# Field sums of the last group in two parts by batches, with copies of the last chunks moved from ScalarE to VectorE

### What does this kernel compute?

```python
e = jnp.stack([tbl_f[ids[:, f]] for f in range(39)], axis=1)      # 512 x 39 x 32
conv1 = jnp.einsum('bid,bjd,ijk->bkd', e, e, W1)                  # 128 outputs
hidden1, final1 = conv1[:, :64, :], conv1[:, 64:, :]
conv2 = jnp.einsum('bid,bjd,ijk->bkd', e, hidden1, W2)            # 128 outputs
z = jnp.sum(jnp.concatenate([final1, conv2], axis=1), axis=2)     # 512 x 192
h = jnp.concatenate([z, dense_ctx], axis=1)
h = jnp.maximum(h @ W_top1 + b_top1, 0.0)                         # 512
h = jnp.maximum(h @ W_top2 + b_top2, 0.0)                         # 256
y = h @ W_top3
```

### What does the change do?

The bounds of the groups move one chunk earlier: the last group has 224 batches instead of 200, the steps of the first two groups start one chunk earlier. Of the last group's field sums, those of the first 168 batches run apart: the two halves of `sum_conv2` before and after chunk 20's Gram, `sum_fin1` after chunk 21's. The other 56 batches follow after the last copies. VectorE copies the turned fields of chunks 20 and 21, and the `gram_x` part of chunks 19 to 21 instead of 20 and 21.

```diff
--- before.py
+++ after.py
@@ -54,13 +54,16 @@
 XG_SLOTS = 8
 Z_SLOTS = 9
 
-GROUP_CHUNKS = [0, 6, 13, CHUNKS]
+GROUP_CHUNKS = [0, 5, 12, CHUNKS]
 GROUPS = [(B0[a], B0[b]) for a, b in zip(GROUP_CHUNKS, GROUP_CHUNKS[1:])]
 G_MAX = max(b1 - b0 for b0, b1 in GROUPS)
-FIRST_STEP = [8, 15]
+FIRST_STEP = [7, 14]
 STEPS = 7
 TAIL = len(GROUPS) - 1
-BY_BOTH = CHUNKS - 2
+
+BY_BOTH = CHUNKS - 3
+
+X_BY_DVE = CHUNKS - 2
 
 
 def batch_of(c, r, n):
@@ -300,22 +303,18 @@
                                    xdiag[:, c % 2, q, :], start=True, stop=True)
                 mm.then_inc(gram_done, 1)
 
-            def sum_conv2(g, i0, i1):
-                b0, b1 = GROUPS[g]
+            def sum_conv2(b0, b1, at, i0, i1):
                 for i in range(i0, i1):
-                    mm = pe.matmul(ps_f[:, 0, 0:b1 - b0], w_c2[:, i, :], gram_g[:, i, b0:b1],
+                    mm = pe.matmul(ps_f[:, 0, at:at + b1 - b0], w_c2[:, i, :], gram_g[:, i, b0:b1],
                                    start=(i == 0), stop=(i == F2 - 1))
-                if i1 == F2:
-                    mm.then_inc(conv2_done, 1)
-
-            def sum_fin1(g, i0, i1):
-                b0, b1 = GROUPS[g]
-                for i in range(i0, i1):
+                return mm
+
+            def sum_fin1(b0, b1, at):
+                for i in range(F2):
                     s = i % 2
-                    mm = pe.matmul(ps_f[s * J:(s + 1) * J, 1, 0:b1 - b0], w_f1[:, i, :], gram_x[:, i, b0:b1],
+                    mm = pe.matmul(ps_f[s * J:(s + 1) * J, 1, at:at + b1 - b0], w_f1[:, i, :], gram_x[:, i, b0:b1],
                                    start=(i < 2), stop=(i >= F2 - 2))
-                if i1 == F2:
-                    mm.then_inc(fin1_done, 1)
+                return mm
 
             def top1_tile(g, m, bank):
                 b0, b1 = GROUPS[g]
@@ -340,10 +339,12 @@
                     pe.wait_ge(g_copied, BANK0[GROUP_CHUNKS[g + 1]])
                     if g > 0:
                         pe.wait_ge(y_copied, g)
-                if step in (0, 1):
-                    sum_conv2(g, 10 * step, 10 * (step + 1))
+                if step == 0:
+                    sum_conv2(*GROUPS[g], 0, 0, F2 // 2)
+                if step == 1:
+                    sum_conv2(*GROUPS[g], 0, F2 // 2, F2).then_inc(conv2_done, 1)
                 if step == 2:
-                    sum_fin1(g, 0, F2)
+                    sum_fin1(*GROUPS[g], 0).then_inc(fin1_done, 1)
                 if step in (3, 4):
                     for m in (2 * (step - 3), 2 * (step - 3) + 1):
                         if m == 0:
@@ -377,17 +378,23 @@
                 for g in range(TAIL):
                     if 0 <= c - FIRST_STEP[g] < STEPS:
                         finish_step(g, c - FIRST_STEP[g])
+            b0, b1 = GROUPS[TAIL]
+            early = B0[BY_BOTH]
+            pe.wait_ge(y_copied, TAIL)
+            pe.wait_ge(g_copied, BANK0[BY_BOTH])
+            sum_conv2(b0, early, 0, 0, F2 // 2)
+            turn_h(LAST)
             turn_x(LAST)
             for k in range(BANKS[LAST - 1]):
                 gram(LAST - 1, k)
-            turn_h(LAST)
+            sum_conv2(b0, early, 0, F2 // 2, F2)
             for k in range(BANKS[LAST]):
                 gram(LAST, k)
-            pe.wait_ge(y_copied, TAIL)
+            sum_fin1(b0, early, 0)
             pe.wait_ge(g_copied, BANK0[CHUNKS])
-            sum_conv2(TAIL, 0, F2)
+            sum_conv2(early, b1, early - b0, 0, F2).then_inc(conv2_done, 1)
             pe.wait_ge(gx_copied, BANK0[CHUNKS] - BANK0[BY_BOTH])
-            sum_fin1(TAIL, 0, F2)
+            sum_fin1(early, b1, early - b0).then_inc(fin1_done, 1)
             pe.wait_ge(conv2_copied, TAIL + 1)
             pe.wait_ge(fin1_copied, TAIL + 1)
             top1_banks = [ps_h[:, 0, :], ps_h[:, 1, :], ps_t[:, :], ps_x[:, :]]
@@ -487,18 +494,16 @@
                         finish_step(g, c - FIRST_STEP[g] - 1)
                 if c > 0:
                     copy_hx(c - 1)
-                    copy_x(c - 1)
+                    if c - 1 < X_BY_DVE:
+                        copy_x(c - 1)
                 copy_h(c)
                 if c > 1:
                     for k in range(BANKS[c - 2]):
                         copy_gram(c - 2, k)
-            finish_step(TAIL - 1, STEPS - 1)
-            copy_x(LAST)
-            for k in range(BANKS[LAST - 1]):
-                copy_gram(LAST - 1, k)
             copy_hx(LAST)
-            for k in range(BANKS[LAST]):
-                copy_gram(LAST, k)
+            for c in (LAST - 1, LAST):
+                for k in range(BANKS[c]):
+                    copy_gram(c, k)
             copy_conv2(TAIL)
             relu1(TAIL, 0, ps_h[:, 0, :])
             relu1(TAIL, 2, ps_t[:, :])
@@ -521,6 +526,14 @@
                     dv.tensor_tensor(z[:, k % Z_SLOTS, cols], ops[:, c % 2, a, cols], ops[:, c % 2, b, cols],
                                      ALU.mult).then_inc(z_made, 1)
 
+            def dve_copy_x(c):
+                dv.wait_ge(x_turned, c + 1)
+                dv.tensor_copy(by_run(hx[:, c % 2, 0:QUADS[c], J:HX], c), x_parts(c))
+                for y in range(QB):
+                    rows = slice(y * D, (y + 1) * D)
+                    op = dv.tensor_copy(by_run(xdiag[rows, c % 2, 0:QUADS[c], y * F:(y + 1) * F], c), x_parts(c)[rows])
+                op.then_inc(x_copied, 1)
+
             dv.wait_ge(ids_loaded, 32)
             dv.tensor_tensor(idx[:], ids_sb[:], base_sb[:, 0:1].to_broadcast([X3, COL0[-1]]),
                              ALU.add).then_inc(idx_made, 1)
@@ -535,6 +548,8 @@
                     make_z(c, t)
             n = GROUPS[TAIL][1] - GROUPS[TAIL][0]
             for c in range(BY_BOTH, CHUNKS):
+                if c + 1 < CHUNKS:
+                    dve_copy_x(c + 1)
                 for k in range(BANKS[c]):
                     dv.wait_ge(gram_done, BANK0[c] + k + 1)
                     dv.tensor_copy(*gram_part(gram_x, J, F, 0, c, k))
```

### Where does the old version spend its time?

How to read it: one execution, slowest core, us unless ns; L and a number is a source line. 1 busy time by engine, 2 the same in 40 slices (tenths; PEclk the granted TensorE clock), 3 DMA queues, 4 the chain that set the end, 5 groups by cost and what they waited for, 6 DMA issues and landing times.

```text
span 305.5 us, 4015 instructions
## 1 busy us (share of the span) xinstructions
PE 251.3 (82%) x1351; PEld 152.8 (50%) x1351; DVE 163.1 (53%) x325; ACT 153.6 (50%) x343; POOL 183.4 (60%) x176
## 2 busy tenths in 40 slices
PE   0006395997897998999999899799999999956996
PEld 0003142634534544756755555456766655935964
DVE  4756384484585477368358358266558368312011
ACT  0000203368358458647747837737566757995001
POOL 4777778787777777787877778787878200000000
PEclk9999877898998999999999999999999999975899
DMA  7746647648557656755855855846855854000000
GB/s 247 247 132 164 179 119 248 177 119 241 175 156 208 201 170 168 223 169 146 232 170 136 230 181 132 239 128 165 242 162 161 226 168 126 23 0 2 0 2 0
DMA packets 26710, 47.46 MB, mean 155 GB/s; under 512 B 6270, under 2 KB 14679, under 8 KB 26562
## 3 DMA queue, kind: packets, MB, share of 16 engines
q1 hardware_dynamic: 19710, 41.03, 43.6%
q0 software_dynamic: 5504, 2.61, 6.6%
q10 hardware_dynamic: 1476, 3.57, 3.4%
HBM read 42.01 MB, written 5.15 MB: 154 GB/s over the span
## 4 chain that ended last, share of the span: by engine, by line
POOL 39%; PE 28%; issue 12%; DMA 10%; ACT 6%; SPq 4%; DVE 1%; POOLq 0%
POOL xg L256 39%; PE ps_h L267 12%; DMA spill<-xg 5%; PE ps_f L306 5%; PE ps_g L299 3%; SPq L234 3%; DMA ops<-spill 2%; PE ps_f L315 2%; DMA xg<-table_in,idx 2%; ACT gram_g L432 1%; ACT gram_g L431 1%; ACT xdiag L426 1%; SPq L238 1%; PE ps_t L277 1%; PE ps_g L330 1%
## 5 line engine op out<-in xcount | busy, mean ns | idle before, releaser
L256 POOL DMA_INDIRECT xg<-table_in,idx x172 | 183.2, 1065 | 55.8 <-issue 51.5
L521 DVE TENSOR_TENSOR z<-ops 117x384 f32<-117x384 f32 (+1 forms) x308 | 144.9, 539 | 98.2 <-DMA ops<-spill 98.1
L267 PE MATMUL ps_h<-z,w_pair 117*64 117x384 f32 (+1 forms) x616 | 147.4, 529 | 44.9 <-DVE z L521 44.7
L267 PEld LDWEIGHTS ps_h<-z,w_pair 117*64 117x64 f32 x616 | 60.6, 143 | 122.0 <-DVE z L521 86.9
L418 ACT COPY hx<-ps_t 128x384 f32<-128x384 f32 (+1 forms) x22 | 10.4, 473 | 90.0 <-PE ps_t L277 90.0
L299 PE MATMUL ps_g<-xdiag,hx 128*103 128x156 f32 x256 | 40.3, 308 | 4.1 <-ACT gram_x L435 2.4
L299 PEld LDWEIGHTS ps_g<-xdiag,hx 128*103 128x103 f32 x256 | 35.7, 176 | 5.3 <-issue 2.3
L426 ACT COPY xdiag<-ps_x 32x234 f32<-32x234 f32 (+1 forms) x88 | 30.1, 342 | 0.8
L431 ACT COPY gram_g<-ps_g 64x240 f32<-64x240 f32 (+1 forms) x43 | 24.5, 570 | 2.0 <-PE ps_g L299 1.5
L432 ACT COPY gram_g<-ps_g 64x228 f32<-64x228 f32 (+1 forms) x43 | 23.5, 547 | 0.5
L434 ACT COPY gram_x<-ps_g 39x240 f32<-39x240 f32 x40 | 23.1, 577 | 0.5
(11 more groups left out here) (62 smaller groups left out, 84.7 us busy)
## 6 DMA issues: line engine op xcount, KB each, us to landing
ops<-spill SPq DMA_DIRECT2D x84, 351.0 KB
ops<-spill SPq DMA_DIRECT2D x46, 117.0 KB
spill<-xg SPq DMA_DIRECT2D x42, 117.0 KB
xg<-table_in,idx POOLq DMA_INDIRECT x172, 4.0
w_c<-w_c_in ACTq DMA_DIRECT2D x1, 1280.0 KB, 6.3
w_t<-w_t_in ACTq DMA_DIRECT2D x2, 512.0 KB, 8.8
w_f<-w_f_in ACTq DMA_DIRECT2D x1, 640.0 KB, 7.5
w_pq<-w_pairs_in ACTq DMA_DIRECT2D x1, 204.8 KB
```

What stands on the lines that cost most here:

```text
L256: gp.indirect_dma_start(out=xg[:, c % XG_SLOTS, n * D:(n + 1) * D], out_offset=None, in_=table, in_offset=bass.IndirectOffsetOnAxis(ap=idx ...
L267: mm = pe.matmul(ps_h[s * J:(s + 1) * J, c % 2, 0:half], w_pair[:, t, :], z[:, (TILES * c + t) % Z_SLOTS, s * half:(s + 1) * half], start= ...
L521: dv.tensor_tensor(z[:, k % Z_SLOTS, cols], ops[:, c % 2, a, cols], ops[:, c % 2, b, cols], ALU.mult).then_inc(z_made, 1)
```

### How fast was the old version?

| | us |
|---|---|
| median of 3 runs | 306.6 (305.57 to 309.71) |
| the profiled execution | 307.48, span 305.5 |
| busy: TensorE matmul / weight load | 251.3 / 152.8 |
| busy: VectorE / ScalarE / GpSimd | 163.1 / 153.6 / 183.4 |

### What was predicted before the run?

The end was taken as bound by ScalarE's PSUM copies, then TensorE's sums, then small layers. Sums ending at 287.2 instead of 293.3 us, layers 0.9 longer, net about 5 less small waits: 302.0 us, range 299.0 to 305.3.

### Did it help?

The kernel now needs 2.7% less time.

The kernel after takes 298.63 us (median; 296.14 to 302.17), the kernel before 306.09 us in the same comparison. The ratio is 0.9726 with a 95% interval of 0.967 to 0.9783: faster by 8.4 us, 6.6 to 10.1 by the interval. The ratio is of fast runs alone and so leaves out the slowest run of the kernel after, which is the profiled one; the medians, over all runs, differ by 7.5 us.

What follows compares the result with a forecast made beforehand.

Steps and rivals of the forecast that it cites:

- the chain: Kernel's end: ScalarE copies out of PSUM until 280.4 us, TensorE sums conv2 (9.18) and fin1 (3.56), small layers to 305.5.
- full clock: TensorE from about 267.9 us, after the second bank of chunk 19's Gram: busy without large gaps, so not slowed to 0.50.
- the pricing of TensorE's terms: Times set for TensorE's turns, Gram products and both parts of the sums, which then end at about 287.2 us, not 293.3.
- fin1 over the narrow second part: Last group's last 56 batches: 40 products with half the weight columns, put at 2.5 us.
- The second part of the sums: Last group's last 56 batches, 40 products each, bound by weight loads: conv2 4.8 us (4.1 to 7.2), fin1 2.5.
- conv2 over 168 batches: First part of the last group's sums: 40 products at 0.15 us each, 6.1 us.
- The turns of chunk 21: On TensorE, after chunk 18's copies and ahead of the last sums: put at 0.5 us.
- small waits: Unsized loss in the kernel's end, taken off a net gain of about 5 us.
- The strongest way to a slower time: Waits before chunk 20's Gram drop the clock; 80 wide and 80 narrow products take nearly twice as long; end near 311 us.

### Why was the prediction right in its mechanism and too small in its size?

The main cause of the measured gain is that the last group's sums no longer wait for ScalarE's chain of copies. Measured from the end of ScalarE's copies of chunk 18, the sums ended after 26.4 us before the change and after 18.1 with it; the wider dense layers took 0.9 us back, and the tail, from that same point to the end of the span, went from 38.6 to 31.2 us. In the kernel before, ScalarE's last copy came 13.5 us after chunk 18's, and the sums began behind it. Moving only the copies to VectorE, with the sums unsplit and unmoved, took 6.3 us off the tail; splitting the sums with the copies left on ScalarE and the groups' bounds moved took off 5.1, or 7.0 against the kernel with the bounds alone moved (40.5 us); the whole change took off 7.4. In the tails, two ways round one wait don't add up; the whole times, with intervals of 2 to 3 us either way, are too coarse to show it.

The prediction named the chain (ScalarE's copies, then conv2 and fin1, then the layers) and summed what would be left for TensorE from the end of chunk 18's copies on. That held: no gap on TensorE between the second bank of chunk 19's Gram and the last sum, and full clock throughout. It forecast 302.0 us with a range from 299.0; measured were 298.63 us, a gain of 8.4 us (6.6 to 10.1) where 4.6 was forecast. It gave a gain of over 2% a chance of 0.25 and a time within 2% one of 0.70; the ratio measured is a gain of 2.7%. The step that failed is the pricing of TensorE's terms, above all of fin1 over the narrow second part, put at 2.5 us where 1.33 was measured. From the end of chunk 18's copies to the last sum the forecast had 20.3 us; it took 18.1. By terms:

- The second part of the sums, 40 narrow products each, was put at 4.8 us for conv2 and 2.5 for fin1. They took 4.60 and 1.33 us, 1.4 us less in all. conv2's figure was nearly right; fin1 was taken as half of conv2 because it has half of the weight columns, but a product (one of the 40 matmul records) took 0.033 us against 0.115, under a third.
- conv2 over 168 batches was put at 6.1 us from a dense layer's 0.15 us a product and took 5.70, 0.14 a product. The 0.15 came from a row of the timeline, where a row begins before the one ahead of it has ended: each half of conv2 stands there at 3.01 us and takes 2.85 in the chain. The turns of chunk 21 were put at 0.5 us and added 0.2 to the chain. Together 0.7 us.
- The forecast's terms came to a gain of 5.2 us, of which it took off 0.6 for small waits. The chain after shows none before the last sum.

These add up to 2.7 us, and with the forecast's gain of 4.6 they give 7.3, about the 7.4 that the tail shows. The rest of the measured 8.4 us is inside the interval of the comparison. That it came from the groups' steps running earlier was tested: moving the bounds alone made the kernel slower, by a factor of 1.0073 (1.0025 to 1.012), and its tail longer by 1.9 us, so no gain ahead of the tail shows.

The strongest way to a slower time, a fall of the clock in the waits before chunk 20's Gram, did not come about. The 311 us given for it don't follow from its terms either: 16.4 us of products that take nearly twice as long would add some 13 to 16 us to 302.0. The granted clock was 1.00 from 265 to 290 us, where before it had gone to 0.63 and then 0.50 while TensorE was busy for 2.6 of 5 us. The Trainium skill (TensorE: Matmul & The Clock Gate, "What's actually happening") has the array run at 1.2 or 2.4 GHz depending on how busy it has been; the trace agrees, with 0.50 and 1.00 as its levels. What the half clock had cost was measured: with added products that only kept TensorE busy, the kernel before had a clock of 1.00, conv2 took 7.00 us instead of 9.18, and the tail was 2.65 us shorter. So the half clock was worth about a third of the gain. In the kernel after it is gone together with the waits: TensorE is busy for all of 270 to 285 us, at a clock of 1.00.

The forecast gave conv2's narrow products wide bounds, 4.1 to 7.2 us, and fin1's a single figure without bounds, which is the one that was off by the most. A border one chunk earlier shows what binds: with 80 batches in the second part instead of 56, conv2's second part stayed at 4.69 us against 4.67, with 4.54 us of weight loads in both, and the tail went from 31.2 to 30.2 us because the first part became narrower: its conv2 went from 5.70 to 4.90 us and its fin1 from 3.00 to 2.60, while fin1 of the second part rose from 1.33 to 1.56. The Trainium skill (TensorE: Matmul & The Clock Gate, "LDWEIGHTS (loading the stationary operand)") says that a load's time goes by its columns; its formula gives an estimate of 107 ns for 128 of them and of 53 ns for 64. The trace is near the first, with 114 ns a load in conv2. It disagrees with the second: fin1's 40 products ended with their loads within 1.33 us, 33 ns each, and here the measurement decides. Why they are so short stays open.

### What carries over to other kernels?

Where an engine copies at the end of a kernel and another waits for it, moving the copies and moving work into the wait are two ways round one wait: each alone may give most of the gain, as 6.3 and 5.1 of 7.4 us did here, so size them together by the longer chain that is left. When work is split by width, the narrow part may be bound by its weight loads, as conv2 was here at 56 and at 80 columns; then a wider second part costs conv2 nothing there and shortens the first part. Don't carry such a price over to products with fewer weight columns: with 56 columns of data, half the weight columns cost under a third here. Compare tails from a common event when the part ahead of it varies by more than the change gives.

### What did the runs show of the hardware that was not expected?

A conv2 product with 128 weight columns took 0.115 us at 56 and at 80 columns of data, 0.1225 at 144 and 0.14 at 168. A fin1 product with 64 weight columns, alternating between two halves of the PSUM partitions, took 0.033, 0.039 and 0.075 us at 56, 80 and 168. So narrow products with half the weight columns cost well under half, which the wide ones (0.089 against 0.175 us at 200 columns and full clock) didn't show. Whether the loads of the two halves overlap was not tried.
